# Reordering the products of a software-pipelined graph kernel: plain products in one stretch, z and p in alternating halves

### Which function is being tuned?

```python
# layer 0: x (64,128,256), adj (64,128,128), W (256,512)
agg = einsum('bij,bjf->bif', adj, x) / max(sum(adj, -1), 1e-6)
x1  = layernorm(x + relu(concat([x, agg]) @ W.T))
# layer 1: H = (adj != 0), Be = 1/sum_nodes(H), Dn = 1/(H @ adj[0])
def conv(x, W, b):
    return Dn * (H @ (Be * (H.T @ (x @ W.T)))) + b
h   = layernorm(relu(conv(x1, W1, b1))) * gamma + beta     # 512 hidden
out = layernorm(x1 + (conv(h, W2, b2) + x1))
```

### What does the change do?

TensorE's order in the loop becomes y, half of z, p of graph 0, the other half of z, p of graph 1, q, G, x turned, f, adjacency turned, squares, u. The other three engines' orders are changed to go with it: on VectorE the q of pair c-2 is taken off first, the first norm's parts come between the low parts of h, and the low part of x, the second residual, the sums of h and the low part of u close the step; on ScalarE the scaled edges come between the two copies of y; on GpSimd one addition of squares comes ahead of the first norm's root. `x1_b2` gets four slots for two. At the start the first weights are turned in the banks of z, and the first y product begins with their high part. The last step and the drain keep an order like the one before.

```diff
 # TensorE
+            def first_y():
+                pe.wait_ge(s_x_t, 1)
+                for n, (a, b) in enumerate(((HIGH, HIGH), (LOW, HIGH), (HIGH, LOW))):
+                    for k in range(KD):
+                        pe.wait_ge((s_w_hi, s_w_lo)[b][0], k + 1)
+                        last = mm(ps_y[0][:, :], x_t[a][:, 0, k, :], wab[b][:, k, :], start=(n == 0 and k == 0),
+                                  stop=(n == 2 and k == KD - 1))
...
+            def hidden(i, c, b):
...
+                pe.wait_ge(s_u_t, nth(i, c))
+                if later(i, c, 1) and z_banks(i, c) is ps_z:
+                    pe.wait_ge(s_q, nth(i, c - 1, 2, b))
+                for m in (2 * b, 2 * b + 1):
...
             def step(i, c):
...
+                y_product(i, c, 0)
+                y_product(i, c, 1)
+                hidden(i, c - 1, 0)
+                neighbours(i, c, 0)
+                hidden(i, c - 1, 1)
+                neighbours(i, c, 1)
...
+                for order in H_ORDER:
+                    project(i, c - 1, order)
+                edge_products(i, c)
+                turn_x(i, c + 1)
...
+                if live(i, c - 2):
                     for g in range(2):
                         pe.wait_ge(s_pre1, nth(i, c, 2, g))
+                        mix_q(i, c - 2, g)
+                turn_adj(i, c + 1)
+                sum_h_sq(i, c - 1)
+                move_u(i, c)
 # VectorE, a step of the loop
+                if live(i, c - 2):
+                    take_q(i, c - 2)
+                low_yb(i, c, 0)
+                if live(i, c - 3):
+                    gather(i, c - 3, pre2[:, (c - 3) % 2], stats2, s_pre2, s_stats2)
+                low_yb(i, c, 1)
+                if live(i, c - 3):
+                    merge(i, c - 3, stats2, mv2, veps2, s_mv2, s_veps2)
+                add_y(i, c, 0)
+                if live(i, c + 2):
+                    mark_edges(i, c + 2)
+                low_h(i, c - 1, 0)
+                add_y(i, c, 1)
+                gather(i, c, pre1, stats1, s_pre1, s_stats1)
+                low_h(i, c - 1, 1)
+                merge(i, c, stats1, mv1, veps1, s_mv1, s_veps1)
                 if live(i, c + 2):
                     sum_adj(i, c + 2)
+                norm1(i, c)
+                scale_g(i, c)
...
+                if live(i, c - 3):
+                    shift_rows(i, c - 3)
+                low_part(x_t, ps_x_t[:, :], s_x_hi, s_x_t, nth(i, c + 1))
+                if live(i, c - 2):
+                    add_residual(i, c - 2)
+                invert_counts(i, c + 1)
+                take_sums(i, c - 1)
                 if live(i, c + 2):
                     invert_sums(i, c + 2)
+                spread_of_h(i, c - 1)
+                low_u(i, c)
 # ScalarE, a step of the loop
+                    copy_yb(i, c, 0)
...
+                    scale_edges(i, c)
+                    copy_yb(i, c, 1)
+                    scale_adj(i, c + 1)
+                    relu_h(i, c - 1, 0)
+                    relu_h(i, c - 1, 1)
+                    square_h(0)
+                    square_h(1)
+                    copy_x_t(i, c + 1)
+                copy_adj_t(i, c + 1)
+                high_u(i, c)
+                if live(i, c - 3):
+                    write_out(i, c - 3)
 # GpSimd
+                if live(i, c - 1) and not is_last(i, c - 1):
+                    sum_half(nc.gpsimd, pool, i, c - 1, 0)
+                if live(i, c) and not is_last(i, c):
                     inverse_root(i, c, rstd1[:, :], veps1, s_veps1, s_rstd1)
```

More of the change, by code:

```diff
@@ L136, in gnn_hypergraph_kernel @@
         ps_vec = bank[1][:, 3 * P:3 * P + 3 * KH]
-        ps_w2_sum, ps_beta = bank[2][:, 0:D], bank[5][:, D:2 * D]
+        ps_w2_sum, ps_beta = bank[2][:, 0:D], bank[3][:, D:2 * D]
         ps_edges_t = bank[1][:, 0:2 * (P + 2)].rearrange("p (g e) -> p g e", g=2)
@@ L289, in later, with sum_half @@
             return not isinstance(i, int) or c >= least
+        def sum_half(ops, eng, i, c, b):
+            eng.wait_ge(s_h_sq, nth(i, c, 2, b))
+            ops.tensor_tensor(h_sq2[:, b], h_sq[:, 2 * b], h_sq[:, 2 * b + 1], ALU.add).then_inc(s_h_sq2, 1)
         def sum_squares(ops, eng, i, c):
-            for b in range(2):
-                eng.wait_ge(s_h_sq, nth(i, c, 2, b))
-                ops.tensor_tensor(h_sq2[:, b], h_sq[:, 2 * b], h_sq[:, 2 * b + 1], ALU.add).then_inc(s_h_sq2, 1)
+            sum_half(ops, eng, i, c, 1)
             eng.wait_ge(s_h_sq2, nth(i, c, 2, 1))
@@ L511, in first_copies, with high_u, write_out, tail_step @@
                 scale_adj(0, 1)
[L513 to L524, removed]
+            def high_u(i, c):
+                act.wait_ge(s_u_ps, nth(i, c))
+                nc.scalar.activation(u_t[HIGH][:, :], ps_u_t[:, :], ACT.Copy).then_inc(s_u_hi, 1)
+            def write_out(i, c):
+                act.wait_ge(s_shift2, nth(i, c))
+                if later(i, c, 2):
+                    act.wait_ge(s_stored[c % 2], loads(i, c - 2))
+                for g in range(1 if is_last(i, c) else 2):
+                    nc.scalar.activation(out_sb[:, c % 2, g], pre2[:, c % 2, g], ACT.Identity,
+                                         bias=shift2[:, c % 2, g:g + 1],
+                                         scale=rstd2[:, c % 2, g:g + 1]).then_inc(s_out, 1)
+            def tail_step(i, c):
+                if live(i, c):
+                    scale_edges(i, c)
+                    copy_yb(i, c, 0)
+                    copy_yb(i, c, 1)
                 if live(i, c - 1):
@@ L529, in step @@
                     square_h(1)
-                if live(i, c + 1):
-                    copy_adj_t(i, c + 1)
-                    scale_edges(i, c + 1)
                 if live(i, c):
-                    act.wait_ge(s_u_ps, nth(i, c))
-                    nc.scalar.activation(u_t[HIGH][:, :], ps_u_t[:, :], ACT.Copy).then_inc(s_u_hi, 1)
+                    high_u(i, c)
                 if live(i, c - 3):
[L537 to L543, removed]
+                    write_out(i, c - 3)
+            def step(i, c):
+                if is_last(i, c) or is_drain(i, c):
+                    tail_step(i, c)
+                    return
+                if is_step(i, c, 0):
+                    first_copies()
+                else:
+                    copy_yb(i, c, 0)
+                    if is_step(i, c, 1):
+                        act.wait_ge(s_centred, 1)
+                        nc.scalar.activation(w2c[HIGH][:, :], w2g[:, :], ACT.Copy).then_inc(s_w_hi[2], 1)
+                    scale_edges(i, c)
+                    copy_yb(i, c, 1)
+                    scale_adj(i, c + 1)
[5 more added lines that the diff above has]
+                copy_adj_t(i, c + 1)
+                high_u(i, c)
+                if live(i, c - 3):
+                    write_out(i, c - 3)
             for n, vec in enumerate((b1, gamma, beta)):
@@ L685, in low_u, with add_y @@
                 low_part(u_t, ps_u_t[:, :], s_u_hi, s_u_t, nth(i, c))
-            def add_y(i, c):
+            def add_y(i, c, g):
                 dve.wait_ge(s_x_in[c % AHEAD], arrivals(i, c))
[L690 to L694, removed]
+                dve.wait_ge(s_p_ps, nth(i, c, 2, g))
+                nc.vector.scalar_tensor_tensor(
+                    out=pre1[:, g], in0=ps_y[g][:, 0:D], scalar=0.0, in1=x_sb[:, c % AHEAD, g],
+                    op0=ALU.max, op1=ALU.add).then_inc(s_pre1, 1)
             def norm1(i, c):
@@ L711, in first_step @@
                 low_part(x_t, ps_x_t[:, :], s_x_hi, s_x_t, 2)
-                add_y(0, 0)
+                add_y(0, 0, 0)
+                add_y(0, 0, 1)
                 gather(0, 0, pre1, stats1, s_pre1, s_stats1)
@@ L723, in first_step, with shift_rows, take_sums, spread_of_h @@
                 centre_w2()
+                invert_sums(0, 2)
                 low_u(0, 0)
[L725 to L732, removed]
+            def shift_rows(i, c):
+                dve.wait_ge(s_rstd2, nth(i, c))
+                nc.vector.scalar_tensor_tensor(out=shift2[:, c % 2], in0=mv2[:, :, 0], scalar=-1.0, in1=rstd2[:, c % 2],
+                                               op0=ALU.mult, op1=ALU.mult).then_inc(s_shift2, 1)
+            def take_sums(i, c):
+                dve.wait_ge(s_q_ps, nth(i, c))
+                for g in range(2):
+                    nc.vector.tensor_copy(hsum[:, g], ps_q[g][:, D:D + 3:2]).then_inc(s_hsum, 1)
+            def spread_of_h(i, c):
+                dve.wait_ge(s_hsum, nth(i, c, 2, 1))
+                nc.vector.scalar_tensor_tensor(out=mean_sq[:, :], in0=hsum[:, :, 0], scalar=1.0 / HID ** 2,
+                                               in1=hsum[:, :, 0], op0=ALU.mult, op1=ALU.mult).then_inc(s_mean_sq, 1)
+                dve.wait_ge(s_mean_sq, nth(i, c))
+                nc.vector.scalar_tensor_tensor(out=var_h[:, :], in0=hsum[:, :, 1], scalar=1.0 / HID,
+                                               in1=mean_sq[:, :], op0=ALU.mult, op1=ALU.subtract).then_inc(s_var_h, 1)
```

(200 more changed lines are left out.)

60 lines of the change are left out of this document (19 added, 41 removed).

### Where does the old version spend its time?

One profiled execution on the slowest core, in us unless ns is written; L12 is line 12 of the kernel. 1 busy time (PEld: TensorE's weight loads), 2 busy tenths in 40 slices (PEclk: granted clock), 3 DMA queues, 4 the chain that ended last, 5 costly groups with the idle time before them and its releaser, 6 DMA issues.

```text
span 443.7 us, 10106 instructions
## 1 busy us (share of the span) xinstructions
PE 424.8 (96%) x3053; PEld 394.6 (89%) x3053; DVE 375.1 (85%) x1229; ACT 288.7 (65%) x686; POOL 232.4 (52%) x334
## 2 busy tenths in 40 slices
PE   5879999999999999999999999999999999999992
PEld 3669999899999999999999999999999999999991
DVE  3686898998889888888989898889889888988775
ACT  2645666567676766677676667667666767676572
POOL 2155445555664455656555655654456555544541
PEclk9989999999999999999999999999999999999998
DMA  6635245544658564455677655456545456112102
GB/s 140 172 76 41 42 70 62 82 79 74 61 65 72 75 82 74 79 65 59 64 80 74 83 78 69 48 62 80 79 76 81 74 68 58 50 38 36 37 24 72
DMA packets 48556, 31.09 MB, mean 70 GB/s; under 512 B 10764, under 2 KB 48024, under 8 KB 48536
## 3 DMA queue, kind: packets, MB, share of 16 engines
q1 hardware_dynamic: 47712, 29.80, 47.7%
q10 hardware_dynamic: 824, 1.05, 0.6%
HBM read 22.42 MB, written 8.42 MB: 70 GB/s over the span
## 4 chain that ended last, share of the span: by engine, by line
PE 87%; DVE 6%; issue 2%; DMA 1%; ACT 1%; POOL 1%; SPq 0%; POOLq 0%; DVEq 0%
PE bank L906 43%; PE bank L1001 20%; PE bank L918 6%; PE bank L979 6%; PE bank L1009 3%; PE bank L939 3%; PE bank L880 3%; PE bank L896 2%; DMA hub_sb<-in_adj_dram 1%; PE bank L899 1%; PE bank L851 1%; DVE yb_low L662 1%; DVE q_sb L668 1%; DVE stats L643 1%; DVE safe L603 1%
## 5 line engine op out<-in xcount | busy, mean ns | idle before, releaser
L377 POOL TENSOR_TENSOR rstd<-veps,minus_half 128x2 f32<-128x2 f32 x64 | 48.2, 753 | 114.8 <-DVE veps L652 113.2
L463 ACT ACTIVATE h<-bank,vec_cols 128x256 f32<-128x256 f32 x128 | 53.7, 471 | 51.3 <-PE bank L906 51.3
L295 POOL TENSOR_TENSOR h_sq<-h_sq 128x256 f32<-128x256 f32 x62 | 47.2, 784 | 46.0 <-ACT h_sq L471 36.4
L1001 PE MATMUL bank<-w2c_high,h_high 128*128 128x258 f32 x256 | 68.4, 293 | 0.2 <-ACT h_high L467 0.2
L1001 PE MATMUL bank<-w2c_low,h_high 128*128 128x258 f32 x256 | 65.3, 282 | 0.0
L657 DVE TENSOR_TENSOR h_low<-h,h_high 128x512 fp32r<-128x512 f32 x64 | 44.8, 700 | 13.8 <-ACT h_high L467 10.9
L906 PE MATMUL bank<-u_t_high,w1t_low 128*128 128x256 f32 x256 | 52.0, 285 | 0.0
L906 PE MATMUL bank<-u_t_low,w1t_high 128*128 128x256 f32 x256 | 52.0, 285 | 0.0
L906 PE MATMUL bank<-u_t_high,w1t_high 128*128 128x256 f32 x256 | 51.9, 284 | 0.0
L499 ACT ACTIVATE yb_high<-bank 128x256 fp32r<-128x256 f32 x64 | 24.7, 385 | 39.9 <-PE bank L906 39.6
L1001 PEld LDWEIGHTS bank<-w2c_high,h_high 128*128 128x128 f32 x256 | 48.7, 190 | 0.5 <-DVE q_sb L668 0.4
(11 more groups left out here) (105 smaller groups left out, 1117.1 us busy)
## 6 DMA issues: line engine op xcount, KB each, us to landing
x_sb<-in_x_dram SPq DMA_DIRECT2D x32, 256.0 KB, 10.7
out_dram<-out_sb SPq DMA_DIRECT2D x32, 256.0 KB, 2.3
adj_sb<-in_adj_dram SPq DMA_DIRECT2D x32, 128.0 KB, 7.9
hub_sb<-in_adj_dram SPq DMA_DIRECT2D x32, 128.0 KB, 10.1
dn_wide<-dn_rows SPq DMA_DIRECT2D x30, 128.0 KB, 4.1
w_raw<-in_L_gnn_W_dram ACTq DMA_DIRECT2D x2, 512.0 KB, 10.0
w_raw<-in_L_gnn_W_dram SPq DMA_DIRECT2D x1, 512.0 KB, 3.9
dn_rows<-dn SPq DMA_DIRECT2D x30, 1.0 KB
```

The lines of the kernel that those rows point to most:

```text
L295: ops.tensor_tensor(h_sq2[:, b], h_sq[:, 2 * b], h_sq[:, 2 * b + 1], ALU.add).then_inc(s_h_sq2, 1)
L377: nc.gpsimd.tensor_tensor(rstd, veps[:, :], minus_half[:, :], ALU.pow).then_inc(s_rstd, 1)
L463: nc.scalar.activation(h[:, m], z_banks(i, c)[b][:, (m % 2) * 2 * P:(m % 2 + 1) * 2 * P], ACT.Relu, bias=b1_col[:, m:m + 1]).then_inc(s_h, 1)
L1001: mm(ps_q[g][:, 0:D + 2], h_split[part][:, m, g, :], w2c[other][:, m, :], start=((part, m, other) == (HIGH, 0, HIGH)), stop=((part, m) == ...
```

### What were the times without the change?

| | |
|---|---|
| time, median of 3 runs | 448.83 us (444.63 to 451.42) |
| profiled execution, its own time | 446.11 us |
| its span | 443.7 us |
| busy in the span: PE, DVE, ACT, POOL | 424.8, 375.1, 288.7, 232.4 us |
| from 202 to 254 us (52 us): PE, DVE, ACT, POOL busy | 52.00, 46.55, 35.96, 28.88 us |
| granted TensorE clock there | 1.00 |
| one step on TensorE, 229.87 to 242.85 us | 12.98 us |
| of it q, u, squares | 2.95, 0.94, 0.47 us |
| y, x turned, G, p | 2.89, 0.44, 0.36, 0.90 us |
| z, f, adjacency and edges turned | 2.87, 0.86, 0.30 us |

### What did the forecast say?

TensorE was taken to bound the loop, at 12.98 us a step. Border savings of 5.8 us, part expected to be given back, and a start gain about cancelled by VectorE gave 448.8 - 5.3 = 443.5 us, range 437.5 to 453 us.

### Did it help?

Run time went up by 6.2%.

The changed kernel takes 476.32 us (474.54 to 478.6) against 449.72 us for the kernel before in the same runs: ratio 1.0622, 95% interval 1.0585 to 1.0658. It is slower by 6%; forecast were 443.5 us and a range of 437.5 to 453 us.

What follows compares the result with a forecast made beforehand.

Steps and rivals of the forecast that it cites:

- The step that was taken for a saving: TensorE in the loop: of about 0.3 us a step lost at fp32/fp32r borders, 0.2 us saved over about 29 steps, 5.8 us.
- The rest of the 0.3 us: TensorE at the second graph's p: three products take 0.46 us instead of 0.35, counted as 0.11 us lost a step.
- The gain expected at the start: First y product need not wait for the low weights: perhaps 0.5 us, about taken back by VectorE's longer first step.
- The way to the other side: Bank shared by z and q: slack falls to about 0.1 us; a 0.5 us wait a step would give 457.5 us.
- The bound: TensorE in the loop, busy for all 52 us; only shortening its own sequence or making it wait counts; VectorE next, 46.55 us.

### Why was the prediction wrong?

**The main cause: VectorE's first norm is held up by GpSimd, on a chain that now sets the step.** In the kernel before, the two operations of the first norm took 0.73 us a step; in the changed one they take 1.61 us, because GpSimd's two additions of squares start 0.07 us ahead of them and each operation ends only some 0.15 us behind an addition. With one of the two operations reading its data from PSUM, no order changed and nothing left out, they took 0.87 us and the kernel 460.1 us instead of 476.3. Its ratio to the kernel before was 1.0291 instead of 1.0622: that one block is worth about half of the loss, some 15 us of 27. With GpSimd's later additions left out the ordinary step was 13.01 us instead of 13.87.

**What is left is partly of the same kind, and shown only in part.** In the run without that block the low part of h, the floors' maximum (a small VectorE operation on the adjacency's sums) and other operations of VectorE still take longer beside GpSimd. With the scaled q taken ahead of the adjacency's sums as well, steps in which VectorE got to the low part of h first took 12.91 us and steps in which GpSimd came first took 13.16 us. No run took every such block away. So it stays open how what is left at a ratio of 1.0291, some 13 us, divides between them, the new sequence's own length and the late signals told of below.

**The step that was taken for a saving did not exist.** The prediction counted 0.3 us a step for borders between plain fp32 and fp32r products on TensorE and took 0.2 us of it as gain. It read the first product of p (the neighbours' part), 0.21 us instead of 0.115, as a loss, and left out that the products of G (a graph's 128x128 matrix) in front of it showed 0.37 us where they show 0.44 us when another plain product follows. G and p together take 1.16 us in both kernels. The column sums of the squares even got longer: 0.37 us ahead of y, 0.47 us or more ahead of u, while u and y, where they do not wait, keep their 0.89 and 2.89 us. The rest of the 0.3 us, 0.11 us ahead of the second graph's p, was one step's: p's median in the kernel before is 0.79 us, not 0.90. The shortest ordinary steps of the new order, in which the trace names no wait of TensorE, take 12.91 us, while the old order's are of 12.63 to 12.79 us, and of 13.04 us once in four. The gain expected at the start does not show either: the first write of G to SBUF came at 19.60 us, before it was 18.83 us.

**The way to the other side was seen, at too low a price and in part at the wrong place.** The prediction named VectorE's work between the squares and the scaled q, with about 0.1 us of slack left at z (the hidden layer's products), and put 0.5 us a step on it, 0.3 us net, and a chance of 0.12 on a time over 2% slower. The slack was lost indeed, but z cost only 0.17 us (y to z 3.06 us instead of 2.89). TensorE waited mostly at the start of y: u to y took 1.59 us instead of 0.89. There y needs the second residual, which now stands on VectorE behind the norm. The prediction also took VectorE's durations over unchanged from the kernel before. How long a step's norm takes depends on what GpSimd does at that moment, and the new order moved GpSimd's additions too: the step grew by 1.09 us.

**The bound was right only for the old order.** That TensorE is busy all the time was true before the change: with half of the first norm's statistics left out, which is 0.27 us less for VectorE, the kernel before still took 444.6 us (ratio 0.9955) and its ordinary step 12.78 us. VectorE's 5 us of idle time in 52 were its slack. With one more addition put on GpSimd beside the norm, the old order took up a held operation of 0.4 us with at most 0.1 us of loss, and lost 1.1 us in the steps in which two more were held.

### What carries over to other kernels?

When an order is changed, redo the timeline of VectorE and GpSimd side by side and ask which of two operations that share SBUF will now start first; durations from the old trace hold only while the neighbours keep their places. Look for time lost at a border by adding up both sides of it, over many steps, because what the first product behind it seems to lose the last one ahead may have been credited. Before filling TensorE's last gap, count the slack of the engine that comes next, as it is what pays for the new order.

### What did the runs show of the hardware that was not expected?

In some steps TensorE's signals come late in the products behind q. In one step of the changed kernel the turned x was issued at 189.04 and its modelled end is 189.64, while ScalarE, which waited for nothing else, was released at 191.94 (the view's "remote" is a release that it can put to no instruction):

```profile
189.04 0.60 PE L960 MATMUL bank<-ident,x_sb 128*128 128x128 f32 x4
...
191.94 0.60 ACT L495 ACTIVATE x_t_high<-bank 128x512 fp32r<-128x512 f32 x1 [4.02 <-remote]
192.07 0.42 DVE L660 TENSOR_TENSOR g_sb<-bank,dn_wide 128x256 f32<-128x256 f32 x1 [1.26 <-remote]
...
192.55 1.16 PE L996 MATMUL bank<-g_sb,x 128*128 128x128 f32 x8 [1.23 <-DVE g_sb L660]
```

In an ordinary step the same copy starts 0.73 us after the turned x is issued (231.60 to 232.33), here 2.90 us. That step took 15.31 us instead of 13.87, and another 14.70; both together cost 2.3 us of the 30, so it is not the cause of the result. With half of the squares left out seven long steps cost about 13 us together, and in six of them the same copy starts 1.7 to 3.0 us after the turned x is issued. Such steps are mostly the first or the last step of the loop's body of four. Why the signals are late is open; as the ends of products are modelled, the trace does not tell whether the products themselves ran later than shown.
